# The second expert product of a mixture-of-experts kernel: one 512-column product for gelu's high half, and a two-step evacuation on VectorE

## The chip, the cores and the metric

The kernel runs on one core of one Trainium2 chip. The metric is the device time in microseconds (us) from the start of the program to its end. The time before is 520.47 us, the median of three runs (519.36 to 520.62).

## What is computed

Tokens are a [4, 1024, 256] float32 array. They are layer-normed, and the result is x plus an attention part plus a routed feed-forward part. The change touches only the feed-forward part, which in the reference is:

```
for eid in range(e):
    w = jnp.sum(jnp.where(idx == eid, vals, jnp.zeros((), x.dtype)), axis=-1)
    h = jax.nn.gelu(x_flat @ w1[eid].T, approximate=False)
    y = h @ w2[eid].T
    out = out + w[:, None] * y
```

There are 8 experts, each token goes to 2 of them, the model width is 256 and the hidden width 1024. The attention part rolls a softmax over the sequence and so amounts to a convolution with a Toeplitz matrix, followed by a projection with W_O.

## The kernel before

**Tiles.** Tokens are sorted by expert and cut into tiles of 256 rows (TS), each of one expert; for these inputs 33 tiles are run. A tile has two halves of 128 rows, m = 0 and m = 1. The rows are gathered from DRAM by GpSimd (`gather`, L418), three tiles ahead.

**Products in halves.** A float32 factor is split into two bf16 halves, high and low, and a product is made of three bf16 products: high by low, high by high, and low by high. The first expert product (`L844`, 96 matmuls of 256 columns in a tile) writes four PSUM banks. ScalarE takes gelu of each twice, once in float32 (`act`, L641) and once in bf16 (`gh`, gelu's high half, L642), and VectorE subtracts them into `gl`, the low half (L1139).

**The second expert product** is what the change is about. For each half tile m and each of the 8 chunks c of the hidden width, TensorE multiplies `gh` or `gl` (the stationary operand, 128x128) with the chunk's rows of `w2s`. In `w2s` a row holds 512 bf16 values: the high half of the weights in columns 0 to 255 (0:D) and the low half in 256 to 511 (D:2D). All three products of a chunk add up in the same 256 columns `ps_y[m]` of PSUM. `ps_y[0]` and `ps_y[1]` lie in the two banks of `psz`, each in the first 256 of its 512 columns. There are 33 tiles x 2 halves x 8 chunks = 528 such steps of three matmuls.

**Evacuation.** When the last product of a half has ended (`g2_done`), VectorE multiplies the bank by the gate of each row into `y[:, m]` (L1161) and raises `y_done`. GpSimd then scatters `y[:, m]` with an adding DMA to `out` (L451). TensorE waits for `y_done` of the same half of the tile before, ahead of overwriting the bank. VectorE waits ahead of writing `y` until the scatters of the tile before have landed (`acc_out`).

**Around it.** The attention's convolutions (L757, L760) and projections (L811, L820) are put between the products of the tiles, one or two to a tile. VectorE adds the bias to a projection (L1123) and sums the halves of a convolution (L1130); until tile 27 it also makes the low half of a piece of the weights (L1093), just ahead of the first `y` of the tile. Every engine works through its own list in program order.

Of the kernel before, what the change touches and what calls it, by code (L numbers as in the profile page):

```python
# [62 lines left out]
def build(nc, x, wlz, wvT, woT, b_o, w1T, w2T, const_f, const_b, const_h, zeros, out):  # L63
# [7 lines left out]
    with ExitStack() as ctx:  # L71
# [126 lines left out]

        ps_h = [bank[0], bank[1], bank[2], bank[0]]
        ps_c = bank[3][:, :].rearrange("p (l i c) -> p l i c", l=2, c=HG * HD)  # L200
        ps_y = [psz[:, 0, 0:D], psz[:, 1, 0:D]]
        ps_x = bank6

        ps_ot, ps_o = ([b[:, h * D:(h + 1) * D] for b in (bank7, bank[3])] for h in range(2))
# [9 lines left out]
        stage_in = sems(" ".join(f"stage_in{g}" for g in range(PRE + 1)))  # L214
        T_in = sems("T_in0 T_in1")
        g2_in = sems("g2_in0 g2_in1")
        xT_in = sems("xT_in0 xT_in1")
        acc_out, = sems("acc_out")
        consts_done, zpad_done, stats_done, aggr_done, std_done, rstd_done, coef_done, xn_done, xnp_done = sems(
# [443 lines left out]
        def _(pe):  # L663
# [159 lines left out]
            def tile(n, convs, projs):  # L823
# [41 lines left out]
                for m in range(2):  # L865
                    if n > 0:
                        pe.wait_ge(y_done, 2 * n + m - 1)
                    for c in range(KH):
                        if m == 0 and c % 2 == 0:
                            pe.wait_ge(glo_done, 4 * n + c // 2 + 1)  # L870
                        hi, lo = gh[:, c, m * P:(m + 1) * P], gl[:, c, m * P:(m + 1) * P]
                        nc.tensor.matmul(ps_y[m], hi, w2s[:, half[m], c, D:2 * D], start=(c == 0), stop=False)  # L872
                        nc.tensor.matmul(ps_y[m], hi, w2s[:, half[m], c, 0:D], start=False, stop=False)  # L873
                        ins = nc.tensor.matmul(ps_y[m], lo, w2s[:, half[m], c, 0:D], start=False, stop=(c == KH - 1))  # L874
                    ins.then_inc(g2_done, 1)
                    if m == 0:
                        for p in projs[1:] if convs else projs:
                            project_out(*p)
# [8 lines left out]
        def _(v):  # L887
# [246 lines left out]
            def tile(n, convs, projs):  # L1134
                for q in range(4):
                    if q == 2 and len(convs) == 2:
                        conv_sum(NJ * convs[0][0] + convs[0][1], *convs[0])
                    v.wait_ge(gelu_done, 4 * n + q + 1)
                    nc.vector.tensor_tensor(gl[:, 2 * q:2 * q + 2, :].rearrange("p c n -> p (c n)"),  # L1139
                                            act[:, q % 2, :],  # L1140
                                            gh[:, 2 * q:2 * q + 2, :].rearrange("p c n -> p (c n)"),
                                            ALU.subtract).then_inc(glo_done, 1)
                if n == 0:
                    x_lo(1)
                    gates(1)
                if n == 4:
                    v.wait_ge(wo_in, 32)
                if projs and convs:
                    rows(*projs[0])
                if convs:  # L1150
                    conv_sum(NJ * convs[-1][0] + convs[-1][1], *convs[-1])
                if n + 2 < NTILE:
                    x_lo(n + 2)
                    gates(n + 2)
                if n + PRE < NPIECE:
                    split_lo(n, *divmod(n + PRE, 4))
                for m in range(2):
                    v.wait_ge(g2_done, 2 * n + m + 1)
                    if n > 0:
                        v.wait_ge(acc_out, 16 * (acc_before(n - 1) + 2))  # L1160
                    nc.vector.tensor_scalar(y[:, m, :], ps_y[m], gate[:, n % 3, m:m + 1], None,  # L1161
                                            ALU.mult).then_inc(y_done, 1)
                    if m == 0:
                        for p in projs[1:] if convs else projs:
                            rows(*p)
# [64 lines left out]
```

## Time and profile before

| what | value |
|---|---|
| median of 3 runs | 520.47 us |
| the profiled execution's own time | 519.82 us |
| its span in the trace | 518.0 us |
| TensorE matmuls, busy | 499.0 us (96%) |
| TensorE weight loads, busy | 441.6 us (85%) |
| VectorE / ScalarE / GpSimd, busy | 266.4 / 254.8 / 236.9 us |
| mean granted clock of TensorE | 0.996 of full speed |

The profile lists for each group of instructions its source line, engine, operation, output and inputs, the count, then the busy time in us and the mean duration of one in ns, then how long the engine was idle just ahead of it and what ended that. Matmuls overlap in the array, so the listed duration of one (270 ns at 256 columns) is longer than the distance from the start of one to the start of the next. That distance is read from the timeline.

### The profile page before, as it was taken

The page shows a single profiled execution, that of the slowest core. Times are in us where ns is not written, and L with a number is a line of the kernel's source. Part 1 is how long each engine was busy: PE and PEld are TensorE (multiplying, and loading weights), DVE is VectorE, ACT ScalarE, POOL GpSimd, SP SyncE. Part 2 cuts the span into 40 slices and gives each one's busy share as a digit, 9 for nine tenths or more (in the row PEclk, how much of TensorE's full clock was granted, in tenths as well). Part 3 has the DMA queues.
Part 4 walks back from the last instruction along what each step waited for, and adds up shares of the span by engine and source line. Part 5 has one row for each costly group of instructions (what it writes and reads, how often), then busy time and mean ns, then how long its engine had stood idle before and what let it go on. Part 6 is the DMA issues. An engine that isn't in the chain of part 4 may idle for free.

```text
span 518.0 us, 13760 instructions
## 1 busy us (share of the span) xinstructions
PE 499.0 (96%) x4934; PEld 441.6 (85%) x4934; DVE 266.4 (51%) x557; ACT 254.8 (49%) x477; POOL 236.9 (46%) x199
## 2 busy tenths in 40 slices
PE   8898989999999999999999999999999999999992
PEld 7677779899899999999999999999999998888882
DVE  6669865445455444555554444444444445544331
ACT  4967655444344444444444444444444445444240
POOL 3506344444345445454545454545454545556542
PEclk9999999999999999999999999999999999999998
DMA  8992795999979897989799879998998775565654
GB/s 282 442 309 74 226 383 115 277 250 244 231 159 201 179 218 162 194 185 214 156 207 167 208 177 196 183 203 178 185 195 199 181 124 104 84 86 87 88 80 56
DMA packets 91586, 97.04 MB, mean 187 GB/s; under 512 B 40304, under 2 KB 70640, under 8 KB 91440
## 3 DMA queue, kind: packets, MB, share of 16 engines
q1 hardware_dynamic: 73824, 69.20, 52.5%
q0 software_dynamic: 17696, 26.91, 31.1%
q8 instruction: 48, 0.79, 0.6%
q14 instruction: 18, 0.15, 0.1%
HBM read 69.97 MB, written 22.19 MB: 178 GB/s over the span
## 4 chain that ended last, share of the span: by engine, by line
PE 88%; DVE 5%; POOL 2%; issue 1%; DMA 1%; ACT 1%; POOLq 0%; DVEq 0%
PE bank L844 34%; PE bank L872 11%; PE bank L874 11%; PE bank L873 11%; PE bank L757 6%; PE bank L820 6%; PE bank L760 3%; PE bank L769 2%; PE bank L811 2%; DMA x_sorted<-xn_table,list 1%; PE bank L674 1%; POOL out L451 1%; PE bank L684 0%; DVE onehot_v L1056 0%; DVE onehot_r L1049 0%
## 5 line engine op out<-in xcount | busy, mean ns | idle before, releaser
L844 PE MATMUL bank<-xT_split,w1s 128*128 128x256 bf16 (+1 forms) x1632 | 181.9, 270 | 1.0 <-issue 0.9
L641 ACT ACTIVATE gelu<-bank 128x512 f32<-128x512 f32 x132 | 78.8, 597 | 203.8 <-PE bank L844 203.8
L844 PEld LDWEIGHTS bank<-xT_split,w1s 128*128 x1632 | 156.4, 98 | 20.3 <-issue 1.5
L1139 DVE TENSOR_TENSOR gelu_lo<-gelu,gelu_hi 128x512 bf16<-128x512 f32 x132 | 91.4, 692 | 126.7 <-ACT gelu_hi L642 126.7
L418 POOL DMA_INDIRECT x_sorted<-xn_table,list x72 | 86.7, 1205 | 135.4 <-DVE gate L1114 113.1
L872 PE MATMUL bank<-w2s,gelu_hi 128*128 x528 | 143.9, 273 | 0.0
L874 PE MATMUL bank<-w2s,gelu_lo 128*128 x528 | 143.9, 273 | 0.0
L873 PE MATMUL bank<-w2s,gelu_hi 128*128 x528 | 143.9, 273 | 0.0
L451 POOL DMA_INDIRECT out<-y,list x66 | 107.1, 1623 | 56.2 <-DMA out<-attn_rows 27.0
L642 ACT ACTIVATE gelu_hi<-bank 128x512 bf16<-128x512 f32 x132 | 78.2, 592 | 0.0
L1161 DVE TENSOR_SCALAR y<-bank,gate 128x256 f32<-128x256 f32 x66 | 31.7, 481 | 63.7 <-PE bank L874 63.5
L873 PEld LDWEIGHTS bank<-w2s,gelu_hi 128*128 128x128 bf16 x528 | 51.6, 98 | 8.9
L872 PEld LDWEIGHTS bank<-w2s,gelu_hi 128*128 128x128 bf16 x528 | 51.7, 98 | 6.7 <-issue 0.3
L874 PEld LDWEIGHTS bank<-w2s,gelu_lo 128*128 128x128 bf16 x528 | 51.6, 98 | 6.0
L470 POOL DMA_DIRECT2D out<-attn_rows x16 | 20.8, 1302 | 50.0 <-DMA out<-y,list 50.0
L757 PE MATMUL bank<-v_split,toeplitz 128*128 128x256 bf16 (+7 forms) x384 | 41.4, 225 | 0.0
L760 PE MATMUL bank<-v_split,toeplitz 128*128 128x128 bf16 (+7 forms) x384 | 39.2, 195 | 0.0
L757 PEld LDWEIGHTS bank<-v_split,toeplitz 128*128 128x128 bf16 x384 | 32.9, 98 | 1.5 <-issue 0.6
L820 PE MATMUL bank<-w_o,attn_outT 128*128 128x256 f32 x128 | 34.1, 394 | 0.0
L760 PEld LDWEIGHTS bank<-v_split,toeplitz 128*128 128x128 bf16 x384 | 32.3, 97 | 0.2
L706 PE MATMUL bank<-w_v,xnT 128*128 128x256 f32 x128 | 30.5, 382 | 0.0
L706 PEld LDWEIGHTS bank<-w_v,xnT 128*128 128x128 f32 x128 | 23.9, 190 | 3.8
(148 smaller groups left out, 468.6 us busy)
## 6 DMA issues: line engine op xcount, KB each, us to landing
toeplitz<-z_reversed SPq DMA_DIRECT2D x32, 1024.0 KB
w_stage<-w1T SPq DMA_DIRECT2D x16, 512.0 KB, 4.4
w_stage<-w2T SPq DMA_DIRECT2D x16, 512.0 KB, 5.6
x_normed<-x SPq DMA_DIRECT2D x8, 512.0 KB, 7.6
xn_table<-x_normed SPq DMA_DIRECT2D x8, 512.0 KB, 12.7
out<-attn_rows POOLq DMA_DIRECT2D x16, 256.0 KB
x_sorted<-xn_table,list POOLq DMA_INDIRECT x72, 5.1
xT_split<-x_halves SPq DMA_TRANSPOSE x66, 6.1
```

What stands on the lines that cost most here:

```text
L418: nc.gpsimd.indirect_dma_start(out=rows_of(n)[:, m, :], out_offset=None, in_=xn_dram[:, :], in_offset=bass.IndirectOffsetOnAxis(ap=idt[:, ...
L451: nc.gpsimd.indirect_dma_start(out=out[:, :], out_offset=bass.IndirectOffsetOnAxis(ap=idt[:, 2 * n + m:2 * n + m + 1], axis=0), in_=y[:, m ...
L641: nc.scalar.activation(act[:, q % 2, :], ps_h[q][:, :], ACT.Gelu)
L642: nc.scalar.activation(gh[:, 2 * q:2 * q + 2, :].rearrange("p c n -> p (c n)"), ps_h[q][:, :], ACT.Gelu).then_inc(gelu_done, 1)
L757: nc.tensor.matmul(ps_c[:, :, k:NJ, c], tz[:, j % 2, h, 0, t], v[:, :, HG * j + h, 0:NJ - k, :].rearrange("p l j d -> p l (j d)"), start=( ...
L760: ins = nc.tensor.matmul(ps_c[:, 0, k:NJ, c], tz[:, j % 2, h, 1, t], v[:, 0, HG * j + h, 0:NJ - k, :], start=False, stop=(k == NJ - 1), sk ...
L820: ins = nc.tensor.matmul(ps_o[o], aoT[:, o, c, :], wo[:, c, :], start=(c == 0), stop=(c == KD - 1))
L844: ins = nc.tensor.matmul(o[:, rows], w1s[:, half[m], wl, k, c * P:(c + 1) * P], xT[:, n % 2, xl, k, rows], start=(k == 0 and wl + xl == 0) ...
L872: nc.tensor.matmul(ps_y[m], hi, w2s[:, half[m], c, D:2 * D], start=(c == 0), stop=False)
L873: nc.tensor.matmul(ps_y[m], hi, w2s[:, half[m], c, 0:D], start=False, stop=False)
L874: ins = nc.tensor.matmul(ps_y[m], lo, w2s[:, half[m], c, 0:D], start=False, stop=(c == KH - 1))
L1139: nc.vector.tensor_tensor(gl[:, 2 * q:2 * q + 2, :].rearrange("p c n -> p (c n)"), act[:, q % 2, :], gh[:, 2 * q:2 * q + 2, :].rearrange(" ...
```

## The change

The products high by low and high by high of a chunk have the same stationary operand, `gh`. They become one matmul of 512 columns, which writes the whole bank `psz[:, m, :]`: gelu's high half times the weights' high half in columns 0 to 255, and times their low half in 256 to 511. The product of `gl` with the weights' high half stays as it was, in columns 0 to 255. VectorE, which multiplied one 256-column region by the gate, now multiplies columns 256 to 511 by the gate into `y`, waits for that instruction of its own (`ylo_done`), and then multiplies columns 0 to 255 by the gate and adds `y`.

```diff
-        ps_y = [psz[:, 0, 0:D], psz[:, 1, 0:D]]
...
+        ylo_done, = sems("ylo_done")
...
-                        nc.tensor.matmul(ps_y[m], hi, w2s[:, half[m], c, D:2 * D], start=(c == 0), stop=False)
-                        nc.tensor.matmul(ps_y[m], hi, w2s[:, half[m], c, 0:D], start=False, stop=False)
-                        ins = nc.tensor.matmul(ps_y[m], lo, w2s[:, half[m], c, 0:D], start=False, stop=(c == KH - 1))
+                        nc.tensor.matmul(psz[:, m, :], hi, w2s[:, half[m], c, :], start=(c == 0), stop=False,
+                                         skip_group_check=True)
+                        ins = nc.tensor.matmul(psz[:, m, 0:D], lo, w2s[:, half[m], c, 0:D], start=False,
+                                               stop=(c == KH - 1), skip_group_check=True)
...
-                    nc.vector.tensor_scalar(y[:, m, :], ps_y[m], gate[:, n % 3, m:m + 1], None,
-                                            ALU.mult).then_inc(y_done, 1)
+                    nc.vector.tensor_scalar(y[:, m, :], psz[:, m, D:2 * D], gate[:, n % 3, m:m + 1], None,
+                                            ALU.mult).then_inc(ylo_done, 1)
+                    v.wait_ge(ylo_done, 2 * n + m + 1)
+                    nc.vector.scalar_tensor_tensor(y[:, m, :], psz[:, m, 0:D], gate[:, n % 3, m:m + 1], y[:, m, :],
+                                                   ALU.mult, ALU.add).then_inc(y_done, 1)
```

On TensorE, at the first chunk of the half m = 0 of a tile in the middle of the program, the list of before reads (REGISTER_ALU computes an address from the expert's number; each matmul has its own weight load, which the list doesn't show):

```order
L872 REGISTER_ALU [waits glo_done,y_done,wlo_done]
L872 MATMUL bank<-w2s,gelu_hi 128x256
L873 REGISTER_ALU
L873 MATMUL bank<-w2s,gelu_hi 128x256
L874 MATMUL bank<-w2s,gelu_lo 128x256
L872 REGISTER_ALU
```

At the same place the changed kernel has (the lines keep the numbers L872 and L874):

```order
L872 REGISTER_ALU [waits glo_done,y_done,wlo_done]
L872 MATMUL bank<-w2s,gelu_hi 128x512
L874 MATMUL bank<-w2s,gelu_lo 128x256
L872 REGISTER_ALU
L872 MATMUL bank<-w2s,gelu_hi 128x512
```

A matmul of 256 columns, its weight load and an address computation are gone from each step, and the first matmul is twice as wide.

On VectorE, from the gates of one tile to the low half of gelu in the next, before:

```order
L1114 TENSOR_REDUCE gate<-gate_124 128x2 [waits g8_done]
L1093 TENSOR_TENSOR w2s<-w_stage_65,w2s 128x4x256 [waits whi_done]
L1161 TENSOR_SCALAR y<-bank,gate 128x256 [waits acc_out,g2_done] x2
L1139 TENSOR_TENSOR gelu_lo<-gelu,gelu_hi 128x512 [waits gelu_done] x4
L1123 TENSOR_TENSOR attn_rows<-bank,b_o 128x256 [waits acc_out,wo_done]
```

And in the changed kernel (lines after the declaration of `ylo_done` stand one lower; L1165 is the second instruction of the new pair):

```order
L1115 TENSOR_REDUCE gate<-gate_124 128x2 [waits g8_done]
L1094 TENSOR_TENSOR w2s<-w_stage_65,w2s 128x4x256 [waits whi_done]
L1162 TENSOR_SCALAR y<-bank,gate 128x256 [waits acc_out,g2_done]
L1165 SCALAR_TENSOR_TENSOR y<-bank,gate,y 128x256 [waits ylo_done]
L1162 TENSOR_SCALAR y<-bank,gate 128x256 [waits acc_out,g2_done]
L1165 SCALAR_TENSOR_TENSOR y<-bank,gate,y 128x256 [waits ylo_done]
L1140 TENSOR_TENSOR gelu_lo<-gelu,gelu_hi 128x512 [waits gelu_done] x4
```

Each `y` is followed by a second instruction that waits for the first, and `y_done` comes from the second. Nothing moves on ScalarE, GpSimd or in the DMA queues.

## Rows read from the trace of the kernel before

**Rows 1.** The page: span, busy times, and the chain of work by line.

```profile
span 518.0 us, 13760 instructions
...
PE 499.0 (96%) x4934; PEld 441.6 (85%) x4934; DVE 266.4 (51%) x557; ACT 254.8 (49%) x477; POOL 236.9 (46%) x199
...
PE bank L844 34%; PE bank L872 11%; PE bank L874 11%; PE bank L873 11%; PE bank L757 6%; PE bank L820 6%; PE bank L760 3%; PE bank L769 2%; PE bank L811 2%; DMA x_sorted<-xn_table,list 1%; PE bank L674 1%; POOL out L451 1%; PE bank L684 0%; DVE onehot_v L1056 0%; DVE onehot_r L1049 0%
```

**Rows 2.** Windows of the middle: busy of each engine, clock, DMA share, GB/s.

```profile
200.00:300.00 100.00, 100.00 (x1017) 90.11 (x1015) 49.50 (x92) 47.83 (x89) 48.30 (x34) 1.00 0.92 191
```

**Rows 3.** Waits of TensorE on VectorE: us in total, times, longest.

```profile
PE bank L811 <- DVE attn_rows L1123: 0.6, 1, 0.6
```

**Rows 4.** The page's groups of the second product and of its evacuation.

```profile
L873 PE MATMUL bank<-w2s,gelu_hi 128*128 x528 | 143.9, 273 | 0.0
...
L1161 DVE TENSOR_SCALAR y<-bank,gate 128x256 f32<-128x256 f32 x66 | 31.7, 481 | 63.7 <-PE bank L874 63.5
L873 PEld LDWEIGHTS bank<-w2s,gelu_hi 128*128 128x128 bf16 x528 | 51.6, 98 | 8.9
```

**Rows 5.** Timeline of TensorE, a first product and its follower: start, duration.

```profile
300.03 5.40 PE L844 MATMUL bank<-xT_split,w1s 128*128 128x256 bf16 x48
...
305.27 0.40 PE L811 MATMUL bank<-const_f,attn_conv 128*128 128x128 f32 x2
```

**Rows 6.** Timeline of TensorE, a step of the second product.

```profile
308.05 0.27 PE L872 MATMUL bank<-w2s,gelu_hi 128*128 x1
...
308.16 0.27 PE L873 MATMUL bank<-w2s,gelu_hi 128*128 x1
...
308.27 0.27 PE L874 MATMUL bank<-w2s,gelu_lo 128*128 x1
```

**Rows 7.** Timeline of TensorE, attention's values: 256 columns of float32, 512 of bf16.

```profile
29.79 3.62 PE L706 MATMUL bank<-w_v,xnT 128*128 128x256 f32 x16
33.24 0.38 PE L715 MATMUL bank<-v_split,const_b 128*128 128x512 bf16 x1
33.46 1.89 PE L706 MATMUL bank<-w_v,xnT 128*128 128x256 f32 x8
35.19 0.38 PE L715 MATMUL bank<-v_split,const_b 128*128 128x512 bf16 x1
35.40 1.89 PE L706 MATMUL bank<-w_v,xnT 128*128 128x256 f32 x8
```

**Rows 8.** Timeline of TensorE, narrow products of a convolution.

```profile
306.26 0.18 PE L757 MATMUL bank<-v_split,toeplitz 128*128 128x32 bf16 x1
306.28 0.17 PE L760 MATMUL bank<-v_split,toeplitz 128*128 128x16 bf16 x1
```

**Rows 9.** Groups of VectorE by form.

```profile
L1130 DVE TENSOR_TENSOR attn_conv<-bank,conv_lo 128x256 f32<-128x256 f32 x32 | 20.0, 626 | 7.3 <-ACT conv_lo L566 7.3
...
L1123 DVE TENSOR_TENSOR attn_rows<-bank,b_o 128x256 f32<-128x256 f32 x32 | 13.5, 424 | 24.9 <-PE bank L820 21.6 <-DMA out<-y,list 2.9 <-DMA out<-attn_rows 0.4
```

**Rows 10.** Timeline of VectorE around the two evacuations of a tile.

```profile
309.65 0.16 DVE L1111 TENSOR_TENSOR gate<-x_sorted,tile_onehot 128x16 f32<-128x16 f32 x1
309.84 0.17 DVE L1114 TENSOR_REDUCE gate<-gate 128x2 f32<-128x16 f32 x1
...
311.06 0.48 DVE L1161 TENSOR_SCALAR y<-bank,gate 128x256 f32<-128x256 f32 x1
313.50 0.48 DVE L1161 TENSOR_SCALAR y<-bank,gate 128x256 f32<-128x256 f32 x1 [1.96 <-PE bank L874]
315.92 0.69 DVE L1139 TENSOR_TENSOR gelu_lo<-gelu,gelu_hi 128x512 bf16<-128x512 f32 x1 [1.94 <-ACT gelu_hi L642]
```

**Rows 11.** Timeline of GpSimd in a late tile: scatter, then the next gather.

```profile
459.08 1.56 POOL L451 DMA_INDIRECT out<-y,list  x1 [0.30 <-DVE y L1161]
...
467.17 1.06 POOL L418 DMA_INDIRECT x_sorted<-xn_table,list  x1 [2.42 <-DVE gate L1114]
```

**Rows 12.** Timeline of the end of the span.

```profile
508.80 0.48 DVE L1161 TENSOR_SCALAR y<-bank,gate 128x256 f32<-128x256 f32 x1 [2.14 <-PE bank L874]
509.56 1.57 POOL L451 DMA_INDIRECT out<-y,list  x1 [1.01 <-DVE y L1161]
```

## The prediction

> **What bounds the kernel now.** I read the page's head and its chain of work first. TensorE's matmuls are busy for 499.0 of 518.0 us, and the chain of work that ended last lies on TensorE's lines: the first expert product, the three lines of the second with 11% each, the convolutions and the projections [rows 1]. The reader is to see that no other engine has more than a few per cent of that chain. Then I looked at a stretch of the middle: in the window from 200 to 300 us TensorE is busy for all 100 us at full granted clock, while VectorE, ScalarE and GpSimd are each busy for about half of it [rows 2]. Last I asked what TensorE waits for on the engine that gets new work. On VectorE it waits once for 0.6 us, for the rows of a projection and not for `y` [rows 3]. So in the 33 tiles the time is the sum of the distances from one matmul's start to the next, and what VectorE does counts only where it makes TensorE wait, or after TensorE has ended.
>
> **The distances on TensorE.** The group of the second product lists 273 ns for one matmul and 98 ns for its weight load [rows 4]. The 273 ns are not the price, since matmuls overlap. From the timeline, 48 matmuls of 256 columns start at 300.03 and their follower at 305.27: 5.24 us / 48 = 109.2 ns [rows 5]. A step of the second product shows the same, starts 0.11 us apart [rows 6]. A step of three therefore costs 3 x 109.2 = 327.5 ns, and 528 of them 172.9 us, which is the 33% of the chain.
>
> **What the wide product costs.** The only bf16 matmuls of 512 columns in this kernel are those of L715. From their start to that of the next matmul there are 0.22 us (33.24 to 33.46) and 0.21 us (35.19 to 35.40) [rows 7]. Their neighbours are finer: 16 float32 matmuls of 256 columns take from 29.79 to 33.24, or 215.6 ns each, and 8 take 1.73 us, or 216.3 ns [rows 7]; they move as long a stream as 512 bf16 columns, by the distance that both show. I take 216 ns. So nothing is saved per column: two times 109.2 = 218.4 ns of columns become 216 ns. What goes is a small fixed part of each matmul, 2.4 ns. The new step is 216 + 109.2 = 325.2 ns, 2.3 ns less than 327.5. Over 528 steps TensorE gains 1.2 us. The bounds are the two rounded readings: 0.215 us (the mean of the two) gives a step of 324.2 ns and a gain of 1.7 us, and 0.22 us gives 329.2 ns and a loss of 0.9 us. I take 216 because it rests on 24 matmuls and not on two.
>
> **What the removed weight loads give.** 528 loads of 98 ns, 51.6 us of busy time [rows 4], go, and I cost them at nothing. What hides them is the matmul that runs meanwhile. Two narrow products of a convolution, of 32 and 16 columns, start 0.02 us apart though each has its own load [rows 8], so a load can be had every 0.02 us, and under a product of 109 ns there is ample cover. If the cover were gone, a load would cost 0.02 us, and 528 of them 11 us; but then the 109.2 ns would not have been the same for the first product, which the second matches.
>
> The Trainium skill speaks against this reading at one point. "TensorE: Matmul & The Clock Gate", section Back-to-back issue gap, gives a sustained distance of about 131 ns for a matmul of 512 columns in a stream with weight loads, and about 216 ns for an isolated one. The trace agrees with the second and not with the first, with 0.21 to 0.22 us where each matmul has its load. By 131 ns the sum would be 45 us lower; by the trace it is 1.2 us lower.
>
> The address computations (one fewer per step in the half m = 0) run on TensorE's sequencer ahead of the matmuls; TensorE is busy 100.00 of 100.00 us in the window [rows 2], so they cost nothing now and give nothing.
>
> **What VectorE's second instruction costs.** The trace has no instruction with PSUM, a scalar per row and an SBUF operand at 256 columns. From below: a sum of a PSUM and an SBUF operand of that size takes 424 ns; from above: one with a strided output takes 626 ns [rows 9]. Nothing at all is excluded, since it is an instruction of its own over 256 columns. I take 481 ns, that of the present evacuation, which also reads PSUM and the gate [rows 4]. The wait for its own first instruction I take from the gates, a dependent pair: 309.65 + 0.16 = 309.81, and the next starts at 309.84, 0.03 us later [rows 10]. So `y_done` comes 0.51 us later, with bounds 0.45 and 0.66.
>
> Where does that delay go? Sixty-six of these are 34 us of VectorE work, some 1.0 us a tile. In the middle of the program the first `y` starts at 311.06 and would end at 312.05 and not at 311.54; the second starts at 313.50, after 1.96 us idle, and would end at 314.49; gelu's low half of the next tile starts at 315.92 [rows 10]. So both fit in gaps, with 1.4 us left ahead of the low half, for which TensorE would wait next. Queued behind the pair on VectorE are the other `y` and that low half, nothing more. TensorE itself needs `y_done` of a half only when it comes to the same half of the next tile, after all of that tile's first product. GpSimd issues the scatter; in the late tiles it starts as soon as `y` is there (0.30 us idle at 459.08), so its landing slips by 0.5 us, but the gather that follows waits 2.42 us for a gate anyway [rows 11]. Its cover is that wait; if it were gone, gathers for three tiles ahead would slip by 0.5 us, still without a reader in need of them.
>
> At the end there is no cover. The last `y` starts at 508.80, ends at 509.28, and the scatter starts at 509.56 [rows 12]; the rest of the span is its landing. Here the 0.51 us count in full, once.
>
> **The sum.** -1.2 + 0.5 = -0.7 us. Against the profiled execution's 519.82 us (span 518.0 us and 1.8 us around it) that is 519.1 us. That execution lies 0.65 us under the median of the runs, so against the median it is 520.47 - 0.7 = 519.8 us.
>
> **The rivals.**
> 1. *The wide product costs no less than the two did*: the 2.4 ns belong to the columns and not to the matmul, and only the tail is left: 520.47 + 0.5 = 521.0 us. Against it speak the 215.6 and 216.3 ns [rows 7]. 8%.
> 2. *Slower: a step takes its rounded readings*, 0.22 us for the wide product and 0.11 us for the narrow one that follows, because a change of width costs a few nanoseconds. 0.33 - 0.3275 = 2.5 ns, over 528 steps +1.3 us, and with the tail +1.8: 522.3 us. It decides from a step of 326.5 ns on for slower at all (0.51 us / 528 = 1.0 ns of the gain), and from 329.5 ns on for slower by more than 0.3%. For it: the 0.22 of one reading [rows 7]. Against it: in the convolutions widths change at each product, without a gap to be seen [rows 8]. 6%.
> 3. *The delay of `y` reaches TensorE each tile*, by gelu's low half or by the scatters: 33 x 0.51 = 17 us, 537 us. Against it the 1.4 us that are left and the missing waits [rows 3, 10]. 2%.
> 4. *Faster: the 0.21 reading is right*, or the weight loads do cost something: 327.5 - 319.2 = 8.3 ns a step, -4.4 + 0.5 = -3.9: 516.6 us. Against it the 24 neighbours [rows 7]. 7%.
> 5. *The width of a product hides behind its fixed costs*, and the wide one takes as long as one narrow one, 109.2 ns: a gain of 109.2 x 528 = 57.7 us, with the tail 463.3 us. Both readings of L715 speak against it, at twice that [rows 7]; 1%. The section of the Trainium skill named above, at 131 ns, would lie near it.
>
> **How the numbers follow.** The forecast, a small gain that a measurement hardly sees, gets 76%; with its own bounds (gain of 1.7 and a tail of 0.45, or a gain of 0.4 and a tail of 0.66) it lies between 519.2 and 520.7, and the runs before spread by 1.3 us, so that a median can sit half a microsecond to either side. The range of 8 in 10 takes in rival 1 and this scatter: 518.8 to 521.2 us. A measurement tells this kernel from no change at about 0.3%, or 1.56 us. Faster than that are rivals 4 and 5, 8%, and some 4% of the forecast with scatter; slower are rivals 2 and 3, 8%; the rest, 80%, is within 0.3%.
>
> **What the changed profile would show.** L872 at 128x512 with 528 instances, starts 0.22 and 0.11 us apart, and steps of 0.325 us; weight loads down by 528 and about 52 us; the period of a tile in the middle down by 0.04 us. VectorE up by about 32 us, with the new instruction at 0.48 us, 0.03 us after its partner; still about 1.4 us idle ahead of the next low half, and no new wait of TensorE on VectorE. From the last matmul's start to the last scatter's start about 0.5 us more. The prediction is wrong if a step is not within 324 to 328 ns, if TensorE begins to wait for gelu's low half or for `y_done`, or if the new instruction takes over 0.7 us.

## The result: 0.57% faster, outside the range

The changed kernel takes 516.78 us (median of 8 runs, 515.57 to 518.59), the kernel before, run again beside it, 519.47 us (8 runs). The ratio is 0.9943, with a 95% interval of 0.9922 to 0.9963: 3.0 us less, between 1.9 and 4.1. The forecast was 0.7 us less and a range down to 518.8 us. The direction is right, the size is not, and the time lies under the range. Measured a second time (experiment 10), the change gives 0.9952, with an interval of 0.9933 to 0.9971.

The page of the changed kernel, its head and two of its groups:

```profile
span 513.7 us, 12498 instructions
...
PE 496.4 (97%) x4406; PEld 389.7 (76%) x4406; DVE 297.3 (58%) x623; ACT 254.5 (50%) x477; POOL 235.8 (46%) x199
...
L872 PE MATMUL bank<-w2s,gelu_hi 128*128 x528 | 173.7, 379 | 0.0
...
L1162 DVE TENSOR_SCALAR y<-bank,gate 128x256 f32<-128x256 f32 x66 | 31.7, 480 | 56.2 <-PE bank L874 41.1
```

Against [rows 1, 4] there are 528 weight loads less and 52 us less of their busy time, and 66 instructions and 31 us more on VectorE, as forecast. The timeline of TensorE shows the step of the second product:

```profile
307.01 0.38 PE L872 MATMUL bank<-w2s,gelu_hi 128*128 x1
307.23 0.27 PE L874 MATMUL bank<-w2s,gelu_lo 128*128 x1
307.34 0.38 PE L872 MATMUL bank<-w2s,gelu_hi 128*128 x1
307.56 0.27 PE L874 MATMUL bank<-w2s,gelu_lo 128*128 x1
307.66 0.38 PE L872 MATMUL bank<-w2s,gelu_hi 128*128 x1
```

Two steps take 0.65 us (307.01 to 307.66), 0.325 us each, as forecast and 2.5 ns less than the 327.5 ns from [rows 5]. The end of the program on VectorE and GpSimd, of the changed kernel:

```profile
505.30 0.48 DVE L1162 TENSOR_SCALAR y<-bank,gate 128x256 f32<-128x256 f32 x1 [1.60 <-PE bank L874]
505.81 0.48 DVE L1165 SCALAR_TENSOR_TENSOR y<-bank,gate,y 128x256 f32<-128x256 f32 x1
506.58 1.57 POOL L451 DMA_INDIRECT out<-y,list  x1 [0.99 <-DVE y L1165]
```

From the start of the last `y` to that of the last scatter there are 1.28 us, and 0.76 us in [rows 12]: 0.52 us more, as forecast. So both forecast terms are there at their size, and a gain of some 2 us is there besides. Where is it? The last third of the timeline of TensorE, first product only, shows it. Before:

```profile
470.73 5.40 PE L844 MATMUL bank<-xT_split,w1s 128*128 128x256 bf16 x48
...
483.42 8.35 PE L844 MATMUL bank<-xT_split,w1s 128*128 128x128 bf16 x96
497.93 5.30 PE L844 MATMUL bank<-xT_split,w1s 128*128 128x256 bf16 x47 [0.74 <-issue]
```

and in the changed kernel:

```profile
469.37 5.40 PE L844 MATMUL bank<-xT_split,w1s 128*128 128x256 bf16 x48
...
482.02 7.22 PE L844 MATMUL bank<-xT_split,w1s 128*128 128x128 bf16 x96
494.47 5.40 PE L844 MATMUL bank<-xT_split,w1s 128*128 128x256 bf16 x48
```

The second of each is tile 31, the mixed tile (`MIX`), whose two halves belong to two experts: 96 matmuls of 128 columns instead of the 48 of 256 that every other tile has (the section on the kernel before gives 96 of 256 columns for all tiles, which is wrong: the page counts 1632 matmuls on L844, 32 x 48 + 96). The third is tile 32, behind the branch of `for_tiles`. From tile 30 to tile 31 both kernels take nearly the same time, 12.69 and 12.65 us. From tile 31 to tile 32 it is 14.51 us before and 12.45 us after. The first product of the mixed tile is 1.13 us shorter, and an idle time of 0.74 us ahead of tile 32, put down to "issue", is gone (0.9 us less from start to start of the matmuls around it).

### The profile page after: what moved, and what is told of

The parts are those of the page before. It is cut to its first block, busy times and chain, and to the rows that moved or that the text cites. A ratio compares the mean times of both kernels' runs of the same rounds, so it can differ in the third digit from the quotient of the medians.

```text
span 513.7 us, 12498 instructions
## 1 busy us (share of the span) xinstructions
PE 496.4 (97%) x4406; PEld 389.7 (76%) x4406; DVE 297.3 (58%) x623; ACT 254.5 (50%) x477; POOL 235.8 (46%) x199
## 4 chain that ended last, share of the span: by engine, by line
PE 89%; DVE 5%; POOL 2%; DMA 1%; issue 1%; ACT 1%; POOLq 0%; DVEq 0%
PE bank L844 34%; PE bank L872 22%; PE bank L874 11%; PE bank L757 6%; PE bank L820 6%; PE bank L760 3%; PE bank L769 2%; PE bank L811 2%; DMA x_sorted<-xn_table,list 1%; PE bank L674 1%; POOL out L451 1%; PE bank L684 0%; DVE onehot_v L1057 0%; DVE onehot_r L1050 0%; DVE onehot_a L1054 0%
## 5 line engine op out<-in xcount | busy, mean ns | idle before, releaser
L844 PE MATMUL bank<-xT_split,w1s 128*128 128x256 bf16 (+1 forms) x1632 | 180.8, 270 | 0.2 <-issue 0.2
L872 PE MATMUL bank<-w2s,gelu_hi 128*128 x528 | 173.7, 379 | 0.0
L844 PEld LDWEIGHTS bank<-xT_split,w1s 128*128 x1632 | 156.1, 98 | 22.0 <-issue 0.3
L418 POOL DMA_INDIRECT x_sorted<-xn_table,list x72 | 85.5, 1188 | 127.2 <-DVE gate L1115 103.3
L874 PE MATMUL bank<-w2s,gelu_lo 128*128 x528 | 143.9, 273 | 0.0
L872 PEld LDWEIGHTS bank<-w2s,gelu_hi 128*128 128x128 bf16 x528 | 51.7, 98 | 59.1 <-issue 0.6
L874 PEld LDWEIGHTS bank<-w2s,gelu_lo 128*128 128x128 bf16 x528 | 51.7, 98 | 8.7
L1165 DVE SCALAR_TENSOR_TENSOR y<-bank,gate,y 128x256 f32<-128x256 f32 x66 | 31.9, 484 | 2.4
L1124 DVE TENSOR_TENSOR attn_rows<-bank,b_o 128x256 f32<-128x256 f32 x32 | 13.4, 423 | 23.3 <-PE bank L820 20.3
```

The source lines that it names most:

```text
L418: nc.gpsimd.indirect_dma_start(out=rows_of(n)[:, m, :], out_offset=None, in_=xn_dram[:, :], in_offset=bass.IndirectOffsetOnAxis(ap=idt[:, ...
L844: ins = nc.tensor.matmul(o[:, rows], w1s[:, half[m], wl, k, c * P:(c + 1) * P], xT[:, n % 2, xl, k, rows], start=(k == 0 and wl + xl == 0) ...
L872: nc.tensor.matmul(psz[:, m, :], hi, w2s[:, half[m], c, :], start=(c == 0), stop=False, skip_group_check=True)
L874: ins = nc.tensor.matmul(psz[:, m, 0:D], lo, w2s[:, half[m], c, 0:D], start=False, stop=(c == KH - 1), skip_group_check=True)
```

## Reading the sequencer

Such a row gives the count, then the duration in ns (least, median, most), then the first and last start in us. The load for a tile in the middle, before:

```profile
L824 PEldq TENSOR_LOAD <-tile_place x1: 302/302/302, 298.1 to 298.1; - x1
```

Its first matmul starts at 300.03 [rows 5], 1.94 us later. In the changed kernel at the same tile:

```profile
L824 PEldq TENSOR_LOAD <-tile_place x1: 298/298/298, 296.0 to 296.0; - x1
...
298.95 2.24 PE L844 MATMUL bank<-xT_split,w1s 128*128 128x256 bf16 x19
```

Here the tile's first matmul starts 2.9 us after the load. I call this distance the lead. In both kernels, in each of tiles 1 to 31, the sequencer does this load with exactly 17 matmuls still to start ahead of the tile's first. Seventeen narrow matmuls are 1.9 us, and 17 with every other one wide are 2.9 us (3.0 us ahead of the mixed tile). At this place the lead is a number of matmuls, and the wide product makes it a longer time. The Trainium skill, "TensorE: Matmul & The Clock Gate", section "Architectural detail: the array is 16× 32×32, not 1× 128×128", gives TensorE's queue a depth of 64. If a matmul and its weight load take an entry each, the trace's 17 matmuls are 34 entries; this text goes by the trace's count.

In an ordinary tile a longer lead is worth nothing. In the mixed tile it is worth something. The first product there needs 64 addresses, where the other tiles need 32. The sequencer makes them 0.124 us apart, and 0.132 us on average with its pauses. Before:

```profile
L844 PEldq FUSED_REGOPS  x64: 46/46/51, 483.1 to 491.4; - x64
...
L824 PEldq TENSOR_LOAD <-tile_place x1: 519/519/519, 481.5 to 481.5; - x1
```

and in the changed kernel:

```profile
L844 PEldq FUSED_REGOPS  x64: 46/46/51, 480.6 to 488.9; - x64
```

The addresses take 8.3 us in both. 96 matmuls of 128 columns, paced by themselves, would take some 5.3 us (an estimate: the columns are those of the 5.24 us of [rows 5]). So TensorE is fed by the sequencer in this one product, and in both kernels its last matmul starts 0.10 us after the last address. The first address comes 0.3 us ahead of the product's first matmul before (483.1 and 483.42) and 1.4 us ahead in the changed kernel (480.6 and 482.02). A sequencer that is 1.1 us further ahead makes the product 1.1 us shorter.

The second product of the mixed tile computes an address for each use of the weights' low or high half with gelu's high half: 32 before, 16 in the changed kernel, 0.112 us apart. Then come the load of the number of tiles in use, the branch, and the load of the next tile's expert. Before:

```profile
L306 PEldq TENSOR_LOAD <-tile_place x1: 307/307/307, 496.1 to 496.1; - x1
...
L824 PEldq TENSOR_LOAD <-tile_place x1: 448/448/448, 496.9 to 496.9; - x1
```

From 496.1 to the first matmul at 497.93 there are 1.8 us, and TensorE had run dry by then. In the changed kernel the first of these loads is at 492.4 and the first matmul at 494.47, with no idle time.

There is one thing more in that trace, which sets how much the addresses cost there. In the kernel before the sequencer stands still between its 12th and 13th address of this product, from 492.94 to 493.66, where its list has it wait for the last low half of gelu. VectorE makes that until 493.62:

```profile
492.93 0.69 DVE L1139 TENSOR_TENSOR gelu_lo<-gelu,gelu_hi 128x512 bf16<-128x512 f32 x1 [1.43 <-ACT gelu_hi L642]
```

So its lead is gone there, and only 20 of the 32 addresses (10 of 16 in the changed kernel, after the same wait) lie between this point and tile 32. From it TensorE has some 3.3 us of matmuls left in either kernel (30 x 109.2 ns or 10 x 325 ns). The sequencer needs 4.2 us to its first address of tile 32 before (493.66 to 497.82), and 2.9 us in the changed kernel (491.13 to 493.98). The first leaves TensorE idle, the second doesn't.

This is **theory A**: TensorE's sequencer leads by 17 matmuls at the start of a tile, whatever they last, and in the mixed tile and ahead of tile 32 TensorE waits for addresses and register loads. Its rivals were that the gain comes from the bank's layout or is spread over the tiles (B), that VectorE's second instruction costs more than its tail (C), that the number of address computations alone explains both places (D), or that addresses matter nowhere (E). Two more are asked in experiments 7 and 8: that the stall ahead of tile 32 is the branch (F), and that the lead is a time or a number of bytes (G).

## Experiments

Each kernel's time is its ratio to the kernel before on the same chip. "Inner" is the time from the first expert matmul's start to the last matmul's start, read in the profile: 508.49 - 71.84 = 436.65 us before, and 504.99 - 71.39 = 433.6 us changed. It leaves out the prologue (71.2 to 73.2 us in the twelve profiles) and the landing of the last scatter (the span ends 8.3 to 9.7 us after the last matmul's start), which differ from run to run by more than the effects sought, in no order with the edits. The lead is that of the tiles in the middle. There is one profile of each kernel, so the four columns on the right are single readings.

| kernel | ratio [95%] | inner, us | lead, us | mixed tile's first product, us | start to start ahead of tile 32, us |
|---|---|---|---|---|---|
| before | | 436.65 | 1.94 | 8.35 | 1.01 |
| changed | 0.9943 [0.9922, 0.9963] | 433.6 | 2.9 | 7.21 | 0.11 |
| changed, again | 0.9952 [0.9933, 0.9971] | 433.5 | 2.9 | 7.34 | 0.11 |
| wide cut in two | 1.0007 [0.9995, 1.0018] | 436.95 | 1.94 | 8.52 | 1.06 |
| wide, one evacuation | 0.9921 [0.9903, 0.9940] | 433.6 | 2.9 | 7.47 | 0.11 |
| narrow, one address | 0.9999 [0.9984, 1.0015] | 435.7 | 1.94 | 8.31 | 0.11 |
| wide, two addresses | 0.9957 [0.9940, 0.9974] | 434.8 | 2.9 | 7.74 | 1.04 |
| before, no mixed tile | 0.9942 [0.9926, 0.9959] | 432.8 | 1.94 | 5.24 | 0.11 |
| changed, no mixed tile | 0.9925 [0.9909, 0.9942] | 432.3 | 2.9 | 5.24 | 0.11 |
| before, early load | 0.9997 [0.9982, 1.0013] | 435.9 | 1.94 | 8.34 | 0.19 |
| before, short products last | 1.0081 [1.0054, 1.0108] | 439.9 | 0.98 | 8.52 | 0.91 |
| changed, projections moved | 0.9921 [0.9896, 0.9946] | 433.0 | 2.9 | (with them) | 0.11 |

**1. The wide product cut in two.**

```diff
-                        nc.tensor.matmul(psz[:, m, :], hi, w2s[:, half[m], c, :], start=(c == 0), stop=False,
+                        nc.tensor.matmul(psz[:, m, D:2 * D], hi, w2s[:, half[m], c, D:2 * D], start=(c == 0), stop=False,
+                                         skip_group_check=True)
+                        nc.tensor.matmul(psz[:, m, 0:D], hi, w2s[:, half[m], c, 0:D], start=False, stop=False,
```

> The changed kernel with its wide product cut again into two products of 256 columns, which write the two halves of the bank; VectorE's two-step evacuation stays. Same result as the reference. Theory A (the wide product lets TensorE's sequencer be further ahead in time, by the same 17 matmuls): all of the gain is gone. Matmuls 0.109 us apart, the sequencer at the next tile's first load 1.94 us ahead of its first matmul, the mixed tile's first product takes 8.35 us, the stall ahead of the last tile 1.0 us, and the tail is 0.5 us longer: in all +0.5 us against the kernel before. Rival B (the gain comes from the layout in the bank or from how the evacuation falls): still about -3 us against the kernel before.

Measured: +0.07%, between -0.05% and +0.18%, or +0.4 us for the +0.5 expected. All of the gain is gone, with lead, mixed tile and stall back at their old values:

```profile
483.37 8.53 PE L844 MATMUL bank<-xT_split,w1s 128*128 128x128 bf16 x96
498.11 5.08 PE L844 MATMUL bank<-xT_split,w1s 128*128 128x256 bf16 x45 [0.78 <-issue]
```

B is out: the bank's layout and the evacuation in two steps bring nothing. The width does it.

**2. One evacuation.**

```diff
-                    nc.vector.tensor_scalar(y[:, m, :], psz[:, m, D:2 * D], gate[:, n % 3, m:m + 1], None,
-                                            ALU.mult).then_inc(ylo_done, 1)
-                    v.wait_ge(ylo_done, 2 * n + m + 1)
-                    nc.vector.scalar_tensor_tensor(y[:, m, :], psz[:, m, 0:D], gate[:, n % 3, m:m + 1], y[:, m, :],
-                                                   ALU.mult, ALU.add).then_inc(y_done, 1)
+                    nc.vector.tensor_scalar(y[:, m, :], psz[:, m, 0:D], gate[:, n % 3, m:m + 1], None,
+                                            ALU.mult).then_inc(y_done, 1)
```

> The changed kernel with one evacuation instead of two: the product of gelu's high half and the weights' low half is computed and left out of y. Theory A: -1.4 us by 528 steps of 325.0 and not 327.6 ns, -1.1 us in the mixed tile's first product (7.2 us), -0.9 us at the last tile's start, no longer tail: -3.4 us against the kernel before, so 0.5 us better than the changed kernel. VectorE's waits for scatters to land ahead of y (15 us in the changed kernel) are about gone if the later y brings them, and stay if TensorE's pace does. Rival C (VectorE's second instruction costs more than its tail, by waits in the middle): over 1 us better than the changed kernel.

Measured: -0.79%, or -4.1 us (3.1 to 5.0), where A has -3.4. The inner stretch is the changed kernel's, 433.6 us, in sum: the mixed tile took 0.25 us more here, and stalls of 0.24 us in the middle, which the changed kernel has, are missing. The totals of the two differ by 1.1 us (1.6 us against the repeat), which taken alone would be C's "over 1 us". Their intervals overlap, and the two were not measured beside each other. So C is not shown, and not excluded at the size of some tenths of a us. The waits of `y` for scatters decide nothing: they come to 15.0 us in the changed kernel and 5.1 us here, but 6.2 us in the changed kernel's repeat.

**3. Three narrow products, one address.**

```diff
-                        nc.tensor.matmul(ps_y[m], hi, w2s[:, half[m], c, D:2 * D], start=(c == 0), stop=False)
+                        nc.tensor.matmul(ps_y[m], hi, w2s[:, half[m], c, 0:D], start=(c == 0), stop=False)
```

> The kernel before, with its high-by-low product reading the high half of the weights instead, so that both products of gelu's high half use one address: one address computation a step, three narrow matmuls. The low half of the weights is left out of the second product. Theory A (the lead in matmuls): lead still 1.94 us, so the mixed tile's first product stays at 8.35 us; but the mixed tile's second product needs 16 address computations and not 32 (0.112 us each, 1.8 us of the sequencer's time), so the stall of 1.0 us ahead of the last tile goes: -0.9 us in all. Rival D (the number of address computations explains both): the mixed tile's first product at 7.2 us too, -2.0 us. Rival E (address computations matter nowhere): 0.

The two places come apart. The mixed tile's first product stays at 8.31 us, and the stall ahead of tile 32 is gone:

```profile
496.43 0.27 PE L873 MATMUL bank<-w2s,gelu_hi 128*128 x1
496.54 0.27 PE L874 MATMUL bank<-w2s,gelu_lo 128*128 x1
496.65 3.55 PE L844 MATMUL bank<-xT_split,w1s 128*128 128x256 bf16 x31
```

The inner stretch is 0.9 us shorter, as A had it; the total, at 0.9999 [0.9984, 1.0015], can neither show nor exclude 0.17%. D, which wanted 7.2 us, falls by the profile.

**4. The wide product, two addresses.**

```diff
-                        ins = nc.tensor.matmul(psz[:, m, 0:D], lo, w2s[:, half[m], c, 0:D], start=False,
+                        ins = nc.tensor.matmul(psz[:, m, 0:D], lo, w2s[:, half[m], c, D:2 * D], start=False,
```

> The changed kernel with gelu's low half multiplied by the weights' low half instead of their high half, so that each step needs two address computations again; the product of low by high is replaced. Theory A: steps of 325 ns, lead 2.9 us and the mixed tile's first product 7.2 us as in the changed kernel, but the stall ahead of the last tile is back at about 1.0 us: -1.4 - 1.1 + 0.5 = -2.0 us against the kernel before. Rival D: the mixed tile's first product is back at 8.35 us too: -0.9 us. Rival E: -2.9 us as the changed kernel.

The mirror image: the mixed tile gains by the lead, and the stall is back.

```profile
494.91 0.27 PE L874 MATMUL bank<-w2s,gelu_lo 128*128 x1
495.95 4.32 PE L844 MATMUL bank<-xT_split,w1s 128*128 128x256 bf16 x38 [0.77 <-issue]
```

-2.2 us (1.4 to 3.1) measured, -2.0 expected. The mixed tile's product is at 7.74 and not at 7.21 us. Two registers are loaded ahead of it, one for each half's expert, and both loads took longer here, which eats into the lead (this kernel, then the changed one):

```profile
L824 PEldq TENSOR_LOAD <-tile_place x1: 801/801/801, 479.0 to 479.0; - x1
L825 PEldq TENSOR_LOAD <-tile_place x1: 425/425/425, 480.2 to 480.2; - x1
...
L824 PEldq TENSOR_LOAD <-tile_place x1: 470/470/470, 479.0 to 479.0; - x1
L825 PEldq TENSOR_LOAD <-tile_place x1: 300/300/300, 479.8 to 479.8; - x1
```

The two loads are 0.33 and 0.13 us longer, and from the first load to the first address it is 0.50 us more (2.07 and 1.57), of the 0.53 us in question. In the other kernels, too, a few tenths of the mixed tile's product are the length of these loads in that execution. That doesn't blur the result: it is 8.31 us or more at a lead of 17 narrow matmuls and 7.74 us or less at a lead of 17 with every other one wide.

**5 and 6. No mixed tile**, in either kernel:

```diff
-                half = [e, pe.value_load(tei[0:1, NTILE:NTILE + 1], min_val=0, max_val=NE - 1)] if n == MIX else [e, e]
+                half = [e, e]
...
-                        for m in range(2 if n == MIX else 1):
-                            rows = slice(m * P, (m + 1) * P) if n == MIX else slice(0, TS)
+                        for m in range(1):
+                            rows = slice(0, TS)
```

> The kernel before with the mixed tile (the one tile whose two halves belong to two experts) treated as all others: both halves use the first expert's weights, so the second half of that tile is computed with the wrong expert. Its first product has 48 matmuls of 256 columns and 32 addresses instead of 96 of 128 columns and 64, and its second product computes 16 addresses and not 32. Theory A: that product takes 5.24 us and not 8.35 us (paced by the matmuls again, not by the sequencer), and the stall ahead of the last tile shrinks from 1.0 to at most 0.2 us: -3.9 us against the kernel before. Rival E (addresses matter nowhere): 0, as the columns are the same.

> The changed kernel with the same edit (the mixed tile treated as all others, its second half computed with the wrong expert). Theory A: 5.24 us for the first product of that tile, no stall. What is left between this kernel and the kernel before with the same edit is 528 x 2.6 ns = 1.4 us less and 0.5 us more at the end: -0.9 us, and not the -3 us that the change gives. Against the kernel before: -4.8 us. Rival B (the gain is spread over all tiles): still -3 us between the two.

The first product of tile 31 takes 5.24 us in both, and nothing idles ahead of tile 32. The columns are the same as with the mixed tile, so of the 3.1 us by which it was longer in the kernel before, all but about 0.1 (the 2.4 ns of fixed part for 48 more matmuls) were addresses and the second register load. The medians are 516.42 and 515.52 us, so 0.9 us is left of the change. Their intervals overlap, so this can't be told from zero, but it fits the -0.7 us of the prediction's two terms, and theory A's -0.9, better than B's -3. The inner stretches are 0.5 us apart and not 1.4. The changed one holds a stall of 0.7 us in a middle tile, of which more below. The kernel before gains 3.0 us (2.1 to 3.8) of the 3.9 expected; its profile has 3.85 in the inner stretch.

**7. The load of the number of tiles ahead of the loop**, on TensorE alone (`early` is set for no other engine):

```diff
+            if early:
+                used = eng.value_load(tei[0:1, NTILE + 1:NTILE + 2], min_val=2 * TOK // TS, max_val=NTILE)
             for n in range(MAYBE):
                 units(n)
-            eng.wait_ge(tiles_done, 1)
-            used = eng.value_load(tei[0:1, NTILE + 1:NTILE + 2], min_val=2 * TOK // TS, max_val=NTILE)
+            if not early:
+                eng.wait_ge(tiles_done, 1)
+                used = eng.value_load(tei[0:1, NTILE + 1:NTILE + 2], min_val=2 * TOK // TS, max_val=NTILE)
```

> The kernel before, with TensorE's load of the number of used tiles into a register (0.65 us of its sequencer's time from the load to the branch) put ahead of the first tile instead of between the mixed tile and the branch to the last one. Same result as the reference. Theory A: the stall ahead of the last tile shrinks from 1.0 us to about 0.4 us, nothing else changes: -0.6 us, which the total can hardly show and the trace can. Rival F (the stall is the branch fetching code): stays 1.0 us.

From the start of the last matmul of tile 31 to that of the first of tile 32 there are now 0.19 us:

```profile
498.38 0.27 PE L877 MATMUL bank<-w2s,gelu_lo 128*128 x1
498.57 0.61 PE L847 MATMUL bank<-xT_split,w1s 128*128 128x256 bf16 x4
```

The stall was the sequencer's work around the branch, and not the branch. It shrank by 0.82 us where I expected 0.6; the load of tile 32's expert took 0.31 us here and 0.45 us before, which is 0.14 of the difference. The total, at 0.9997 [0.9982, 1.0013], can't tell.

**8. Short products last.**

```diff
+                        pieces = [(0, P), (P, D)] if m == 1 and c >= 4 else [(0, D)]
+                        for a, b in ((hi, D), (hi, 0), (lo, 0)):
+                            for f, t in pieces:
+                                ins = nc.tensor.matmul(psz[:, m, f:t], a, w2s[:, half[m], c, b:b + t - f],
...
```

> The kernel before, with the last four chunks of the half m = 1 in each tile cut into products of 128 columns (24 instead of 12, both halves fed by the weights' first 128 columns, so that no address is added; these columns of the output are not the reference's). Theory A: the last 17 matmuls of a tile then take 0.95 us instead of 1.94 us, so that the sequencer reaches the next tile only 0.95 us ahead; from its load to the first matmul it needs some 1.1 to 1.3 us, so that each tile begins with a stall of 0.2 to 0.4 us: +6 to +12 us over 31 tiles, and 12 x 2.5 ns a tile (1 us in all). Rival G (the lead is a time or a number of bytes, not a number of matmuls): +1 us.

The lead is 17 matmuls again, and now 0.98 us where nothing stalls: G is out, it is a count. The price is 4.2 us (2.8 to 5.6), 3.2 us of it in the inner stretch, and less than the 6 to 12 expected. The step that was too high is the need. Of the 30 ordinary tiles, the 18 whose load of the expert took 0.4 us or less start without a stall; those with 0.5 to 0.6 us stall by 0.1 to 0.2 us, and the mixed tile, with its two loads, by 0.5 us (start to start). These are the first products of the mixed tile and of tile 32:

```profile
485.97 8.53 PE L844 MATMUL bank<-xT_split,w1s 128*128 128x128 bf16 x96 [0.36 <-issue]
500.68 2.57 PE L844 MATMUL bank<-xT_split,w1s 128*128 128x256 bf16 x22 [0.69 <-issue]
```

**9 and 10. A faster kernel.** If TensorE waits for addresses in the mixed tile, work with fixed addresses should be nearly free there. Two projections are moved from the tile before into it:

```diff
                     ins.then_inc(g1_done, 1)
+                    if n == MIX and q < 2:
+                        project_out(*late_projs[q])
...
-                    if m == 0:
+                    if m == 0 and n != MIX - 1:
                         for p in projs[1:] if convs else projs:
                             project_out(*p)
```

(TensorE's part; VectorE's two bias sums move in the same way.)

> The changed kernel with one more edit: the two projections (units 30 and 31) that stand in the second product of the tile before the mixed one are moved into the mixed tile's first product, one after each of its first two quarters; VectorE's two bias sums move with them. Same result as the reference. Theory A: that first product is paced by the sequencer (64 addresses at 0.124 us, 7.2 us for matmuls that need 5.3), so eight matmuls of 0.216 us with fixed addresses fit into time in which TensorE waits: the tile before gets 1.7 us shorter, the first product with the projections inside at most 0.5 us longer than 7.2: -1.2 to -1.7 us against the changed kernel, about -4.3 us against the kernel before. Rival (that product is paced by TensorE itself): no change against the changed kernel.

> The changed kernel as it is, beside the kernel with the moved projections, on the same chip: -2.9 us against the kernel before, by -1.4 (steps), -1.1 (mixed tile's first product), -0.9 (stall ahead of the last tile) and +0.5 us (end). From the first expert matmul to the last one 433.6 us, as in its first profile, within 0.5 us.

The repeat gives -2.5 us (1.5 to 3.5) and an inner stretch of 433.5 us, as expected. The first product of the mixed tile with the two projections in it:

```profile
480.72 1.50 PE L846 MATMUL bank<-xT_split,w1s 128*128 128x128 bf16 x24
482.06 1.08 PE L822 MATMUL bank<-w_o,attn_outT 128*128 128x256 f32 x4
482.98 1.50 PE L846 MATMUL bank<-xT_split,w1s 128*128 128x128 bf16 x24
484.32 1.08 PE L822 MATMUL bank<-w_o,attn_outT 128*128 128x256 f32 x4
485.24 3.29 PE L846 MATMUL bank<-xT_split,w1s 128*128 128x128 bf16 x48
```

The first two quarters, 24 matmuls each, run at their own pace, 1.34 us (480.72 to 482.06, 482.98 to 484.32): the lead feeds the first, and while a projection runs the sequencer gets ahead for the next. The tile before is 1.7 us shorter (10.92 us from start to start, not 12.65), the mixed one 0.46 longer than in the repeat (13.03 and 12.57): 1.3 us less in the two, within the 1.2 to 1.7 expected. Of the 0.46 us, 0.37 are the load of the expert, which took 0.92 us here and 0.55 in the repeat. The rival, no change, is out by these rows.

The medians are 515.16 us against 517.16 us for the changed kernel beside it. Against the kernel before that is -4.1 us (2.8 to 5.4), with -4.3 expected. The inner stretch is only 0.5 us shorter than the repeat's, since two tiles in the middle stall by 0.85 us together in this profile and by 0.1 in the repeat's. It is the fastest kernel with the reference's whole computation here, by the median; its interval and the changed kernel's, both against the kernel before, still overlap.

## Why the prediction missed, step by step

- **The distances on TensorE**: right. 216 ns for the wide product, 325 ns a step. The gain forecast for 528 steps was 1.2 us.
- **The weight loads**: right that they are hidden. The ordinary tiles gained 0.04 us each (13.26 to 13.22 us from start to start), which is the 16 steps' 2.5 ns, while 16 weight loads of 98 ns went from each. Whether the 2.5 ns are a part of the matmul or of its load no run separates.
- **VectorE's second instruction**: right, 484 ns and a pair 0.51 us apart; the tail is 0.52 us longer.
- **The step that failed** is the term for the address computations, put at nothing: "TensorE is busy 100.00 of 100.00 us in the window [rows 2], so they cost nothing now and give nothing". The same holds for its premise that the time in all 33 tiles is the sum of TensorE's own distances. The window is from the middle. In 31 tiles both hold. In the mixed tile the sequencer paces TensorE, and ahead of tile 32 TensorE waits for it. Two terms were missing from the sum: -1.1 us by the longer lead, -0.9 us by fewer addresses. With them: -1.2 - 1.1 - 0.9 + 0.5 = -2.7 us, within the measured 1.9 to 4.1. Experiments 3 and 4 separate the two, and 5 and 6 take both away. Both terms are read in profiles; the totals confirm their sum and can't confirm each.
- **A rival that came close in number by another cause**: rival 4, 516.6 us against the measured 516.8. Its mechanism is not what happened. It wanted steps of 319.2 ns or weight loads that cost something, and the steps are 325 ns. That it lies near is chance.
- **The range**: its upper end, 520.7 us before the scatter, uses "a gain of 0.4", which no row gives. The bound worked out for the wide product was a loss of 0.9 us, and with it the end would be 522.0 us. The miss is at the other end and doesn't come from this.
- The page of the kernel before had shown where to look. The group of the first product has a second form in it and an idle time by "issue":

```profile
L844 PE MATMUL bank<-xT_split,w1s 128*128 128x256 bf16 (+1 forms) x1632 | 181.9, 270 | 1.0 <-issue 0.9
```

  A timeline of TensorE past 480 us shows the rest, 8.35 us for a product that takes 5.24 us elsewhere, and 0.74 of the idle time.
- **The delay of `y` in the middle**: not as quiet as forecast. "Nothing more" than the other `y` and gelu's low half was right, but `y` itself came late in five places of the changed kernel, for the scatters of the tile before, and this reached TensorE once by 0.2 us and once by 0.04. The prediction counted it as a sign of being wrong if TensorE began to wait for gelu's low half. Here it does so by way of ScalarE, small as it is. Its VectorE timeline there:

```profile
322.12 1.22 DVE L1094 TENSOR_TENSOR w2s<-w_stage,w2s 128x1024 bf16<-128x1024 f32 x1
327.69 0.48 DVE L1162 TENSOR_SCALAR y<-bank,gate 128x256 f32<-128x256 f32 x1 [4.36 <-DMA out<-y,list]
...
329.52 1.28 DVE L1140 TENSOR_TENSOR gelu_lo<-gelu,gelu_hi 128x512 bf16<-128x512 f32 x2
```

Gelu's low half starts late, ScalarE waits 0.95 us for it and then comes late with the operand of a projection, and that tile is 0.2 us longer than its neighbours. The profile of the kernel before has no such wait of `y`. But with three narrow products, one address and one evacuation they occur as well (experiment 3, the row below), and so in experiment 2, with 5.1 us in two places:

```profile
DVE y L1161 <- DMA out<-y,list: 11.2, 5, 4.4
```

There no tile gets longer. So it doesn't take the change to have the waits. That the second instruction turns some of them into a stall (0.1, 0.2, 0.7 and 0.9 us of tile time in four of the five profiles with both the wide product and two evacuations, none of this kind in the other seven) fits, but no run isolates it. A `y` with more buffers was not tried.

## What to carry to other kernels

A window of the middle at 100% says nothing of the odd tile: look through the timeline for the one stretch in which the same work takes longer, and for idle times by "issue", before an instruction off the engine's data path is costed at nothing. TensorE's sequencer has a budget of its own: here 0.11 to 0.13 us for a computed address and mostly 0.3 us, at times over 1 us, for a register load. At the start of a tile it was ahead by a fixed number of matmuls, so products that carry more columns each gave it time, and short ones took it away. A semaphore that its list has it wait for takes the lead away as well. Where products must be short and their addresses computed, work with fixed addresses put between them cost little here.

## What was not expected of the hardware

- The sequencer's load for the next tile came 17 matmuls ahead of that tile's first matmul in tiles 1 to 31 of each kernel, whether those took 0.98, 1.94 or 2.9 us.
- The same TENSOR_LOAD took 0.3 us at its median, but ahead of the mixed tile's product 0.47, 0.52, 0.72, 0.80 and 0.92 us in five kernels, and up to 1.23 us in a tile of the middle (experiment 4), where the lead of 2.9 us covered it.
- The last scatter's landing and the prologue each vary by over 1 us between profiles, which sets how small an effect a total can show here; the inner stretch agreed within 0.1 us between the two profiles of the changed kernel, if partly because a shorter stall in one offset a longer mixed tile.
